# A two-layer block: sorted stores of the expert results, gathered by token behind the tile loop, with the second layer's front in the same stage

### What is the reference?

```python
x = L0_attn_hidden_states
xn = _layernorm(x, axis=-1)
s = _L0_attn_ref(xn, ...)                 # softmax attention inside each of 8 sequences
g = _silu(_L0_ffn_ref(xn, ...))           # 8 experts, the best 2 of each token
x = x + s * g
xn = _layernorm(x, axis=-1)
s = _L1_attn_ref(xn, w_qkv, ..., w_gate, ...)   # 44 shifted offsets, gated
g = _silu(_L1_ffn_ref(xn, ...))           # 64 experts of 32 soft slots
x = x + s * g

# inside _L0_ffn_ref
weights_BTX, indices_BTX = jax.lax.top_k(probs_BTE, 2)
norm_weights_BTX = jax.nn.softmax(weights_BTX, axis=-1)
fuse_BTEF = silu(x @ gating_E) * (x @ up_E)
out_BTD = sum over the 2 chosen experts of norm_weight * (fuse @ down_E)
```

### What was edited?

The finished tiles are stored as they stand, in sorted order, by a plain DMA of SyncE. GpSimd issues only the 39 gathers of x in the loop, and after them makes the constants that it made ahead of the loop before (memsets and selections for the second layer). When all 39 stores have landed, it issues 32 indirect gathers of 128 rows, two for each of 16 token tiles, by the position of each token in the sorted order. The front moves from the second layer's block to the end of the first layer's; the meeting of all engines thus stands behind the projections. Three of the four reciprocal square roots of the front are taken on VectorE by three Newton steps; the last stays on GpSimd, behind its gathers. x is stored to DRAM once and not twice. Some SBUF and PSUM buffers are shared by both layers for this; the steps of the attention in the loop are the same ones (the table is only written another way). The core of the diff:

```diff
-        xd = nc.dram_tensor("l0_x_d", [(1 + 2 * NT) * P, D], F32, kind="Internal").ap()
-        yd = nc.dram_tensor("l0_y_d", [(1 + 2 * NT + ROUTED) * P, D], F32, kind="Internal").ap()
+        stored = [ctx.enter_context(nc.semaphore(f"stored_{n}")) for n in "qkv"]
+
+        xd = nc.dram_tensor("l0_x_d", [TOK, D], F32, kind="Internal").ap()
+        yd = nc.dram_tensor("l0_y_d", [ROUTED * P, D], F32, kind="Internal").ap()
+        qkv_d = nc.dram_tensor("a1_qkv_d", [3, HEADS, HD, BATCH, SEQ], F32, kind="Internal").ap()
...
-                            if g == 0:
-                                sp.dma_start(xd_tiles[:, 0, :], xn[:, 0, :]).then_inc(x_stored, 16)
-                            for k in range(2):
-                                t0 = 1 + k * NT + GT * g
-                                sp.dma_start(xd_tiles[:, t0:t0 + GT, :], group_of(xn, g)).then_inc(x_stored, 16)
+                            sp.dma_start(group_of(xd_tiles, g), group_of(xn, g)).then_inc(x_stored, 16)
...
+                        sp.wait_ge(found_ready, 1)
+                        sp.dma_start(phi_raw, a["phiT"]).then_inc(phi_loaded, 16)
+
+                        for j in range(ROUTED):
+                            sp.wait_ge(y_out, j + 1)
+                            sp.dma_start(yd_tiles[:, j, :], yo[:, j % Y_SLOTS, :]).then_inc(y_stored[j % Y_SLOTS], 16)
+                            if j == PREP_AT + 2:
+                                sp.wait_ge(phib_out, 1)
+                                for n in range(3):
+                                    sp.dma_start(pbd[n:n + 1, :].rearrange("o (p c) -> (o p) c", p=P), phib_parts[:, n, :]).then_inc(phib_back, 16)
+
                         sp.wait_ge(phib_back, 48)
                         sp.wait_ge(consts, 3)
                         sp.dma_start(rows[96:99, :], pbd).then_inc(phib_back, 16)
+                        for j in range(3):
+                            sp.wait_ge(qv_out, 2 * GROUPS - (1 if j == 0 else 0)) if j != 1 else sp.wait_ge(kg_out, 2 * GROUPS - 1)
+                            src = qkT[:, j, :] if j < 2 else vT
+                            sp.dma_start(qkv_d[j].rearrange("h d b n -> (h d) (b n)"), src).then_inc(stored[j], 16)
                         sp.wait_ge(phib_back, 64)
...
+                        def gather(j):
+                            if j >= X_SLOTS:
+                                pool.wait_ge(x_turned, j - X_SLOTS + 1)
+                            nc.gpsimd.indirect_dma_start(xg[:, j % X_SLOTS, :], None, xd, bass.IndirectOffsetOnAxis(ap=source[:, j:j + 1], axis=0)).then_inc(x_got[j % X_SLOTS], 16)
+
+                        pool.wait_ge(x_stored, 16 * GROUPS)
+                        pool.wait_ge(planned, PLAN_SOURCE)
+                        for j in range(ROUTED):
+                            gather(j)
+                        for n in range(X_SLOTS):
+                            pool.wait_ge(x_got[n], 16 * len(range(n, ROUTED, X_SLOTS)))
...
                         pool.sem_inc(consts, 1)
-
-                        def gather(j):
-                            if j >= X_SLOTS:
-                                pool.wait_ge(x_turned, j - X_SLOTS + 1)
-                            nc.gpsimd.indirect_dma_start(xg[:, j % X_SLOTS, :], None, xd, bass.IndirectOffsetOnAxis(ap=source[:, j:j + 1], axis=0)).then_inc(x_got[j % X_SLOTS], 16)
-
-                        def scatter(j):
-                            pool.wait_ge(y_out, j + 1)
-                            nc.gpsimd.indirect_dma_start(yd, bass.IndirectOffsetOnAxis(ap=dest[:, j:j + 1], axis=0), yo[:, j % Y_SLOTS, :], None).then_inc(y_stored[j % Y_SLOTS], 16)
-
-                        pool.wait_ge(x_stored, 16 * (2 * GROUPS + 1))
-                        pool.wait_ge(planned, PLAN_SOURCE)
-                        for j in range(X_SLOTS + 4):
-                            gather(j)
-                        pool.wait_ge(planned, PLAN_DEST)
-                        for j in range(ROUTED):
-                            scatter(j)
-                            gather(j + X_SLOTS + 4) if valid(j + X_SLOTS + 4) else None
+                        pool.wait_ge(planned, PLAN_POS)
+                        for n in range(Y_SLOTS):
+                            pool.wait_ge(y_stored[n], 16 * len(range(n, ROUTED, Y_SLOTS)))
+                        for g in range(GROUPS):
+                            for t in range(GT * g, GT * g + GT):
+                                for kth, dst in enumerate((g_ffn, xn)):
+                                    i = kth * NT + t
+                                    nc.gpsimd.indirect_dma_start(dst[:, t, :], None, yd, bass.IndirectOffsetOnAxis(ap=row_of[:, i:i + 1], axis=0)).then_inc(y_got[g], 16)
+                        pool.wait_ge(y_got[GROUPS - 1], 16 * 2 * GT)
+                        pool.wait_ge(var1_ready, 1)
+                        nc.gpsimd.tensor_tensor(rstd[:, LAST], var[:, LAST], half[:, 0:1].to_broadcast([P, GT]), ALU.pow).then_inc(rstd1_ready, 1)
...
+                        def turn_x1(n):
+                            pe.wait_ge(normed1, n + 1)
+                            for t in range(4 * n, 4 * n + 4):
+                                last = nc.tensor.transpose(lg[:, n, (t % 4) * P:(t % 4 + 1) * P], xn[:, t, :], ident[:, :])
+                            last.then_inc(x1T_ready, 1)
+
+                        def project(n):
+
+                            sl = slice(n * BANK, (n + 1) * BANK)
+                            pe.wait_ge(xl_ready, n + 1)
+                            for j in range(4):
+                                if n > 0:
+                                    pe.wait_ge(qv_out if j % 2 == 0 else kg_out, 2 * n - 1 + j // 2)
+                                nc.tensor.matmul(acc_p[:, j, :], wh1[:, j, :], xh[:, sl], start=True, stop=False)
+                                nc.tensor.matmul(acc_p[:, j, :], wh1[:, j, :], xl[:, sl], start=False, stop=False)
+                                nc.tensor.matmul(acc_p[:, j, :], wl1[:, j, :], xh[:, sl], start=False, stop=True).then_inc(qkv_ready, 1)
+
+                        pe.wait_ge(y_out, ROUTED)
+                        pe.wait_ge(o_out, 2 * GROUPS)
+                        turn_x1(0)
+                        turn_x1(1)
+                        project(0)
+                        turn_x1(2)
+                        project(1)
+                        turn_x1(3)
+                        project(2)
+                        project(3)
...
+                        def scale_first(g):
+                            act.wait_ge(y_got[g], 16 * 2 * GT)
+                            for t in range(GT * g, GT * g + GT):
+                                last = nc.scalar.activation(g_ffn[:, t, :], g_ffn[:, t, :], ACT.Copy, scale=w12[:, 0, t:t + 1])
+                            last.then_inc(scaled, 1)
+
+                        def silu_of(g):
+                            act.wait_ge(mixed, g + 1)
+                            nc.scalar.activation(group_of(g_ffn, g), group_of(g_ffn, g), ACT.Silu).then_inc(silu1, 1)
+
+                        def take_xh(n):
+                            act.wait_ge(x1T_ready, n + 1)
+                            nc.scalar.activation(xh[:, n * BANK:(n + 1) * BANK], lg[:, n, :], ACT.Copy).then_inc(xh_ready, 1)
+
+                        def take_qv(n):
+                            sl = slice(n * BANK, (n + 1) * BANK)
+                            act.wait_ge(qkv_ready, 4 * n + 1)
+                            nc.scalar.activation(qkT[:, 0, sl], acc_p[:, 0, :], ACT.Identity, bias=bqs[:, 0:1], scale=SCALE1).then_inc(qv_out, 1)
+                            act.wait_ge(qkv_ready, 4 * n + 3)
+                            nc.scalar.activation(vT[:, sl], acc_p[:, 2, :], ACT.Identity, bias=cols[:, COL["b1v"]:COL["b1v"] + 1]).then_inc(qv_out, 1)
+
+                        scale_first(0)
+                        scale_first(1)
+                        silu_of(0)
+                        scale_first(2)
+                        silu_of(1)
+                        scale_first(3)
+                        silu_of(2)
+                        take_xh(0)
+                        silu_of(3)
+                        take_xh(1)
+                        take_qv(0)
+                        take_xh(2)
+                        take_qv(1)
+                        take_xh(3)
+                        take_qv(2)
+                        take_qv(3)
...
-                        link(nc.vector.scalar_tensor_tensor(unused[:, :], found[:, ROUTED:2 * ROUTED], 0.0, dump[:, :], ALU.is_equal, ALU.mult))
-                        nc.vector.tensor_tensor(dest[:, :], source_f[:, :], unused[:, :], ALU.add).then_inc(planned, 1)
+                        nc.vector.tensor_copy(row_of[:, :], pos[:, :]).then_inc(planned, 1)
...
+                        def mix(g):
+                            dve.wait_ge(scaled, g + 1)
+                            for t in range(GT * g, GT * g + GT):
```

(168 more changed lines are left out.)

134 lines of the change are left out of this document (23 added, 111 removed).

### What does the profiler show before the change?

How to read it: one execution, slowest core, us unless ns; L and a number is a source line. 1 busy time by engine, 2 the same in 40 slices (tenths; PEclk the granted TensorE clock), 3 DMA queues, 4 the chain that set the end, 5 groups by cost and what they waited for, 6 DMA issues and landing times.

```text
span 568.9 us, 7890 instructions
## 1 busy us (share of the span) xinstructions
PE 447.1 (79%) x2597; PEld 346.3 (61%) x2605; DVE 425.0 (75%) x675; ACT 245.3 (43%) x497; POOL 385.3 (68%) x251
## 2 busy tenths in 40 slices
PE   3646778888950297999999977997974999988582
PEld 3634667676640274555555535897963999978482
DVE  6695364444722976999999986798889688798964
ACT  2312675656633254566666653701660323322240
POOL 5706756466740224999999995970578999999307
PEclk9966899898995589899999999999986999989987
DMA  8911111011215019996000000000000000000212
GB/s 230 310 44 33 51 39 47 27 44 42 50 37 149 0 55 244 129 258 126 0 0 0 0 1 2 0 10 1 1 1 0 2 1 0 0 0 1 96 53 75
DMA packets 30277, 30.75 MB, mean 54 GB/s; under 512 B 3523, under 2 KB 25795, under 8 KB 29606
## 3 DMA queue, kind: packets, MB, share of 16 engines
q1 hardware_dynamic: 27750, 25.24, 18.3%
q0 software_dynamic: 2496, 5.12, 3.3%
HBM read 20.37 MB, written 9.97 MB: 53 GB/s over the span
## 4 chain that ended last, share of the span: by engine, by line
POOL 33%; DVE 15%; PE 8%; issue 7%; ACT 3%; DMA 1%; SPq 1%; POOLq 0%; DVEq 0%
POOL l_Z L892 10%; POOL l_Z L888 8%; POOL l_prod L931 6%; PE l_acc L1408 4%; POOL l_q L938 4%; DVE l_ew L1269 2%; DVE l_prod L1227 1%; DVE l_xs L1251 1%; DVE l_xs L1282 1%; DVE l_sc L1233 1%; POOL l_ew L921 1%; POOL l_sc L943 1%; DVE xn L1227 1%; PE l_acc L1371 1%; PE l_acc L1461 1%
## 5 line engine op out<-in xcount | busy, mean ns | idle before, releaser
L888 POOL TENSOR_TENSOR l_Z<-l_Z,l_am 128x1024 f32<-128x1024 f32 x32 | 61.2, 1913 | 17.8 <-DVE g_ffn L1192 17.2
L1371 PE MATMUL l_acc<-l_Z,l_xs 128*128 128x512 f32 x128 | 64.0, 623 | 7.1 <-POOL l_Z L892 6.9
L931 POOL TENSOR_TENSOR l_prod<-l_sc,l_v 128x2048 f32<-128x2048 f32 (+15 forms) x16 | 60.0, 3749 | 5.0 <-ACT l_sc L1097 3.2
L892 POOL TENSOR_TENSOR l_Z<-l_Z,l_sr 128x1024 f32<-128x1024 f32 x32 | 61.3, 1915 | 1.5 <-DVE l_sr L1198 1.5
L312 POOL DMA_INDIRECT l_y_d<-l_yo,l_dest x39 | 38.6, 991 | 32.3 <-DVE l_yo L674 24.7
L308 POOL DMA_INDIRECT l_xg<-l_x_d,l_source x39 | 39.3, 1008 | 30.8 <-DVE l_dest L638 19.2
L668 DVE TENSOR_TENSOR l_fu<-l_sg,l_mo 128x256 f32<-128x256 f32 x39 | 16.4, 421 | 44.2 <-ACT l_sg L519 43.8
L1439 PE MATMUL l_lg<-l_xh,ph 128*128 128x256 f32 (+1 forms) x128 | 49.1, 384 | 0.0
L1359 PE MATMUL l_lg<-ph,l_xth 128*128 128x512 f32 x64 | 43.9, 686 | 1.8 <-DVE g_ffn L1192 1.7
L1024 ACT ACTIVATE l_Z<-l_Z 128x1024 f32<-128x1024 f32 x32 | 33.9, 1060 | 25.0 <-POOL l_Z L888 25.0
L1017 ACT ACTIVATE l_Z<-l_lg 128x1024 f32<-128x1024 f32 x32 | 32.7, 1023 | 26.6 <-PE l_lg L1362 26.6
(11 more groups left out here) (289 smaller groups left out, 1284.3 us busy)
## 6 DMA issues: line engine op xcount, KB each, us to landing
l_x_d<-xn SPq DMA_DIRECT2D x8, 256.0 KB, 4.6
a_qkv_d<-l_sc SPq DMA_DIRECT2D x2, 1024.0 KB, 4.8
x_res<-in_x SPq DMA_DIRECT2D x4, 256.0 KB, 3.7
l_wgu<-in_gating SPq DMA_DIRECT2D x1, 1024.0 KB, 8.4
l_wgu<-in_up SPq DMA_DIRECT2D x1, 1024.0 KB, 11.2
l_phi_raw<-in_phiT SPq DMA_DIRECT2D x1, 1024.0 KB, 5.5
g_ffn<-l_y_d SPq DMA_DIRECT2D x4, 256.0 KB, 4.6
xn<-l_y_d SPq DMA_DIRECT2D x4, 256.0 KB, 4.8
```

The source lines that it names most:

```text
L888: nc.gpsimd.tensor_tensor(zhalf(v), zhalf(v), over_slots(am, v), ALU.subtract).then_inc(zs, 1)
L892: nc.gpsimd.tensor_tensor(zhalf(v), zhalf(v), over_slots(sr, v), ALU.mult).then_inc(dn, 1)
L931: nc.gpsimd.tensor_tensor(prod[:, k, :, off:], sc[:, t:t + 1, off:].broadcast_to([P, HD, SEQ - off]), vv[:, :, 0:SEQ - off], ALU.mult).the ...
L1371: last = nc.tensor.matmul(acc_p[:, n, :], xs[:, k, :], Z[:, k, n * BANK:(n + 1) * BANK], start=False, stop=True, skip_group_check=True)
```

### How long did it take before?

| What | Before |
|---|---|
| time, median of 3 (lowest to highest) | 571.26 us (570.1 to 572.11) |
| time of the profiled execution | 571.08 us |
| its span in the trace | 568.9 us |
| PE busy | 447.1 us (79%) |
| DVE busy | 425.0 us (75%) |
| POOL busy | 385.3 us (68%) |
| ACT busy | 245.3 us (43%) |
| x gathers (L308), scatters (L312) on POOL | 39.3 us, 38.6 us busy, 39 of each |
| plain loads of the results (L842, L843) | 8 of 256 KB, 4.6 and 4.8 us from issue to landing |

### Did it help?

Slower: a run takes 3.6% more time than it did.

| | Before | After |
|---|---|---|
| time, median | 570.97 us (570.1 to 572.11) | 591.96 us (591.08 to 593.05) |
| ratio to before, 95% interval | | 1.0363 [1.0337, 1.0388] |
| time of the profiled execution, its span | 571.08 us, 568.9 us | 593.05 us, 591.1 us |
| first gather of x issued | 45.68 us | 41.11 us |
| last result copied by VectorE (end of the loop) | 166.28 us | 162.05 us |

The kernel is slower by 21.0 us in the medians. In the two profiled executions, whose spans differ by 22.2 us, 19.3 us of it are there when the second layer's products begin.

The account below looks back on a forecast made before the run. GpSimd's line of 32 gathers was taken to bound the stage behind the loop: 44 + 7 + 11 + 5 = 67 us in place of 47, 20 us more, less 2 in the loop. Expected 589 us, between 580 and 597.

Parts of the forecast that it names:

- the loop would hardly gain from the dropped scatters: Tile loop: GpSimd's scatters do not hold VectorE or TensorE, so dropping them gains only 0 to 4 us.
- the loop would end 2 us earlier: Tile loop: the 2 us taken off the sum as the gain from dropping GpSimd's scatters.
- the last group would arrive 44 us behind the loop: Behind the loop: 32 gathers on GpSimd take 40 us, the last store and last landing about 2 us each.
- some 7 us would pass from the last arrival to its variance: Front behind the last group: one group's way to its variance, no longer hidden by its neighbours, estimated at some 7 us.
- 11 us would follow: Front after the last variance: 1.0 us for the root and about 10 us for the rest, up to the products.
- the meeting would take 5 of the 8 us it had: Meeting of the engines after the front: up to 8 us before, taken as 5 without transfers in flight.
- the largest term: Behind the loop: 44 us until the last group arrives, mostly 32 gathers in line on GpSimd.
- The strongest way to the other side: Tile loop: GpSimd's pitch holds it, some 22 tiles gain 0.9 us each, time near 568 us; faster given 0.06.

### Why was the prediction right?

The main cause of the outcome: the results come back through 32 indirect gathers, issued one after another on GpSimd at 1.25 us each, 40.7 us in a row, where eight plain loads had brought the first group 13.4 us behind the loop and the last 18.8 us; now the last comes 44.7 us behind it. With those gathers alone replaced by plain loads (and the order of the rows left out), the changed kernel took 570.0 us, 0.9972 of the kernel before, in place of 592.0 us at 1.0363. Two other effects of the change about cancel in that run: the front, from its first group to the second layer's products, took 8.4 us longer than before (most of it the Newton steps on VectorE), and the meeting of the engines 7 us less.

1. **That the loop would hardly gain from the dropped scatters** was right. From the first gather to the last result the loop took 120.6 us before and 120.9 us after. Behind the loop's first two tiles, neither TensorE nor VectorE had waited for a gather or a scatter, though GpSimd took 2.55 us for a pair of them.
2. **That the loop would end 2 us earlier** was right in sign by luck: the 2 us stood for the dropped scatters, which gave nothing. The loop started 4.6 us earlier, since GpSimd no longer made the second layer's constants beside VectorE's routing plan. With the constants put back ahead of the gathers, the first gather went from 41.1 to 45.4 us. With the change the loop's end came 4.2 us earlier.
3. **That the last group would arrive 44 us behind the loop**, 32 gathers at the pitch read in the loop and two transfers of about 2 us, was right: 44.7 us. The first came at 13.8 us, forecast 14.
4. **That some 7 us would pass from the last arrival to its variance** was mis-sized: 13.2 us. The sum took one group's chain; VectorE's queue, in its old interleaved order, still held the third group's work behind the last group's mix. That includes 2.2 us of Newton steps, for which the sum had no term. With the queues put group by group that stretch took 6.1 us, the way from the loop to the products went from 70.5 to 64.3 us, and the time was 586.1 us.
5. **That 11 us would follow** (1 for the root, 10 for the rest) was close: 12.0 us. But the 10 came from a stretch before the change in which the other groups' projections run as well, and so it was after: the first projection began at 216.1 us, 3.8 us ahead of the last variance's end, because its split was queued behind the third group's work too. So what fills these 12 us is most of four projections, and not one group's chain.
6. **That the meeting would take 5 of the 8 us it had**, with transfers in flight as its reason, was wrong: it took 0.75 us. What it had waited for is GpSimd's drain (the DRAIN row of its queue at the end of the block, which ends some 6 us behind its last instruction), 7.65 us before and 6.97 us after, which now runs beside the projections. With a 0.1 us memset as GpSimd's last work the meeting took 6.2 us again and the time was 597.5 us.

So the forecast of 589 us fell near the 592 measured because the largest term was read from rows, and partly by luck, since three smaller ones were off in both directions: 6 us too little for the queue order, 4 us too much for the meeting, 2 us too little gain from the loop's start. By the traces the stage behind the loop grew by 23.5 us (20 forecast) and began 4.2 us earlier (2 forecast), which leaves 19.3 us (18 forecast). The rest of the 22.2 us between the two profiled executions, 2.9 us, lies in the second layer, with no cause known.

The strongest way to the other side, that GpSimd's pitch held the loop and 22 tiles would each give 0.9 us back, is ruled out by the loop's unchanged length.

### What carries over to other kernels?

Moving an indirect transfer out of a loop where its engine has slack to a place where nothing else can run turns hidden issue time into path: count the transfers, multiply by the pitch that the trace shows, and compare with the plain transfer that they replace. A stage whose inputs now arrive far apart wants its in-order queues written group by group (worth 6 us here); an interleaved order made for inputs that come together holds early groups behind late ones. When engines meet, read each queue's drain row: an engine has arrived only when its drain has ended, for GpSimd here some 6 us behind its last instruction, and work of other engines can run beside it.

### What did the runs show of the hardware?

**GpSimd's drain.** Behind GpSimd's last instruction the drain lasted longer the more indirect transfers its block had issued. Less the last instruction's own time it was about 6.4 us with 78 of them (before), 5.9 us with 71 (after, and also in the run with a late memset), 3.3 us with 39 (plain loads in place of the later gathers, the last gather of x long done): about 0.083 us for each, worked out from these. At the end of the second layer in the kernel before, which issues none, it lasted 4.58 us and GpSimd's last instructions there 4.48 us. That the count is the cause was not tried by itself.

**GpSimd and VectorE.** In the kernel before, three VectorE instructions of the routing plan were long, while GpSimd made its selections (first the kernel before, then the changed one):

```profile
19.11 7.34 POOL L301 TENSOR_SCALAR_AFFINE_SELECT rows<-rows 32x2048 bf16<-32x2048 bf16 x3
...
20.17 1.43 DVE L584 SCALAR_TENSOR_TENSOR l_q<-l_z,l_descending 128x128 f32<-128x128 f32 x1
21.63 0.28 DVE L585 TENSOR_REDUCE l_first<-l_q 128x16 f32<-128x128 f32 x1
21.95 2.14 DVE L586 TENSOR_TENSOR l_top<-l_q,l_first 128x128 f32<-128x128 f32 x1
24.12 2.46 DVE L588 SCALAR_TENSOR_TENSOR l_z<-l_top,l_ex 128x128 f32<-128x128 f32 x1
```

```profile
20.11 0.29 DVE L676 SCALAR_TENSOR_TENSOR l_q<-l_z,l_descending 128x128 f32<-128x128 f32 x1
...
20.75 0.29 DVE L678 TENSOR_TENSOR l_top<-l_q,l_first 128x128 f32<-128x128 f32 x1
21.08 0.29 DVE L680 SCALAR_TENSOR_TENSOR l_z<-l_top,l_ex 128x128 f32<-128x128 f32 x1
```

The three selections take 2.45 us each, so they end at 21.6, 24.0 and 26.5 us; the three long instructions end at 21.6, 24.1 and 26.6 us. The reduction between them, with one input, took its usual 0.28 us. Together they lost 5.2 us. The Trainium skill, page "SBUF — State Buffer", section "SBUF: two separate sides", states that VectorE (in a two-port mode, or with two inputs in SBUF against a GpSimd instruction that reads SBUF) and GpSimd take a shared pair of ports as a lock for a whole instruction, and the other one waits. The trace agrees: each long instruction has two inputs in SBUF and ends with a selection, which reads and writes the same SBUF rows.

**Late constants are not free either.** In the changed kernel the same selections run inside the loop, at 149.4 to 157.0 us. There one VectorE instruction of 0.7 us took 1.68 us, and the loop kept its length.
